# Gate and up weights loaded under the cell output, squares and logits in attention's tail, and eight unread products ahead of the first expert tile

## The chip, the cores and the metric

One core of a Trainium2 chip runs the whole kernel. The metric is the device time of one execution in microseconds; several executions are timed, and their median is compared. Engines are named TensorE, VectorE, ScalarE, GpSimd and SP (SyncE); the profile calls the first four PE (its weight loads PEld), DVE, ACT and POOL.

## The reference, cut to what matters

A vision tower for 32 images of 96x96: 36 patch tokens, a class token and a second one give T = 38 tokens of E = 256 to an image, 1,216 tokens in all. After a recurrent cell (8 heads of a 32x32 state, 38 steps) follow causal attention with 16 heads and a mixture of 8 experts with two picks for each token.

```python
def _rmsnorm(x, w):
    return x * rsqrt(mean(x * x, -1) + EPS) * w

def _moe(x, w_router, wg, wu, wd):
    probs = softmax(x @ w_router)
    topw, topi = top_k(probs, 2)
    topw = topw / sum(topw)
    g = silu(einsum('td,xdh->txh', x, wg))
    u = einsum('td,xdh->txh', x, wu)
    eo = einsum('txh,xhd->txd', g * u, wd)
    return einsum('txd,tx->td', eo, combine(topw, topi))

h = x + cell(layernorm(x))
n = layernorm(h)
hh = n + attention(_rmsnorm(n, g1))
y = h + hh + _moe(_rmsnorm(hh, g2))
```

The hidden width of an expert is 704. All arithmetic that the change touches is in 4-byte floats.

## The kernel before, in words

The work is a row of stages, each a function with its own block of instructions for every engine; at a block's end all engines wait for one another. The stages are `front_stage` (tokens, keys, values, betas), `scan_stage` (the recurrence, 38 steps), `cell_output_stage` (L683), `rotary_stage` (L870), `attention_stage` (L920), `router_stage` (L1132) and `experts_stage` (L1376). `build` (L1566) allots the tiles: a tile is given back when the `Mem` that made it closes. So `kbd` and `qbd`, the recurrence's keys and queries, live in `cell`, and the expert weights `wg`, `wu` and `wd` in `experts`, which opens only after attention's tiles have gone. Tokens stand in NT = 10 tiles of 128.

`cell_output_stage`: SP issues one store of zeros (L713); ScalarE, TensorE and VectorE make the cell's output, its product with W_out, the norms and their transposes.

`attention_stage`: 16 pairs of images go through a software pipeline of 18 cycles. Then comes the tail: for each of ten token tiles TensorE makes two products with `wo` (L1044), alternating between two banks, and VectorE adds them to `xh_all` (L1126), which is now hh of the reference. After the last of them VectorE adds hh to `h_all` for the final residual (L1129, ten instructions). SP loads twelve small router constants at the stage's start.

`router_stage`: SP issues sixteen loads of the gate and up weights, 704 KB each (L1177), and one of all down weights, 6,144 KB (L1178). ScalarE squares each token tile with an accumulated sum (L1228), takes the root (L1230), VectorE inverts it (L1259) and scales the rows by it and by g2 (L1264). Each tile is then transposed on TensorE (L1196), copied by ScalarE (L1236), multiplied with `w_router` (L1204) and copied by VectorE (L1269). ScalarE then issues ten stores of the scaled rows to `x_rows` in device memory (L1241), waits for the chain's second step and makes the Exp (L1243). VectorE goes on alone with a chain of small dependent steps, each waiting for the one before (`then`): softmax, the two best experts (`chosen`), ranks by two TensorE products (L1214, L1215), running totals by eight scans (L1308), places, and a table by twenty TensorE products (L1219), which VectorE turns into `of_slot` (L1363). GpSimd waits for that and for all ten x_rows stores and gathers the first two tiles of sorted tokens (L1372).

`experts_stage`: TILES = 26 tiles of 128 sorted slots. For each: two transposes of the tokens (L1439), a copy on ScalarE (L1498), gate and up products (L1461: two halves of 352 columns, two banks, two chunks, each product in two passes, 16 in all), Silu on ScalarE (L1514), the product with up on VectorE (L1530), transposes (L1452), copies (L1505, L1507) and the down product (L1474). TensorE runs the transposes and the down product of one tile around the gate and up products of the next. Rows scattered to `y_rows` are read back at the end, weighted, added to `h_all` (L1562) and stored.

The waits that the change moves around are these:

```python
pool.wait_ge(places_ready, 1)        # router, GpSimd
pool.wait_ge(x_out, 16 * NT)
pe.wait_ge(w_in, 16 * 2 * EXPERTS)   # experts, TensorE
turn_x(0, 0, 1)
```

## Time and profile before

| what | value |
|---|---|
| median of 3 runs | 831.32 us (829.9 to 835.07) |
| the profiled execution | 826.59 us, its span 824.5 us |
| mean granted TensorE clock | 0.906 of full |
| PE busy | 643.9 us (78%) |
| DVE, ACT, POOL busy | 366.4, 289.8, 370.5 us |
| HBM read, written | 76.24 MB, 13.50 MB |

Times in the rows below are microseconds from the span's start. A busy TensorE is not one at its peak, since the ends of matmuls are modelled. In brackets behind a row stands how long its engine sat idle before it and what ended that.

### The profile page before, as it was taken

What the parts mean: (1) busy time and instruction counts of PE and PEld (TensorE: products, weight loads), DVE (VectorE), ACT (ScalarE), POOL (GpSimd) and SP (SyncE); (2) the same over time, 40 slices, a digit from 0 to 9 for tenths busy, and PEclk for the clock granted to TensorE, in tenths of its full rate; (3) what the DMA queues carried; (4) which work ended last, traced back from release to release, by engine and by line L of the source; (5) the groups of instructions that cost most, each with busy time, mean ns of one, the idle gap of its engine ahead of it and who ended that gap; (6) DMA issues with size and microseconds to landing.
All of it is one profiled execution on the core that took longest, in us unless ns stands there. A gap on an engine that the chain in (4) does not pass through costs nothing. (4 is left out here: it accounts for less than half of the span.)

```text
span 824.5 us, 13329 instructions
## 1 busy us (share of the span) xinstructions
PE 643.9 (78%) x4600; PEld 409.5 (50%) x4601; DVE 366.4 (44%) x759; ACT 289.8 (35%) x603; POOL 370.5 (45%) x350
## 2 busy tenths in 40 slices
PE   5988758777888775669688888440899999999991
PEld 3645423333333332447467767330566676676760
DVE  2577746455655564543367674546111111111114
ACT  1444435454555554640054543310222222222220
POOL 3567559777989886003666660001122222222110
PEclk9999969899999999769899999655899999999996
DMA  8356279999999991000000000596000000000006
GB/s 305 105 149 157 80 173 230 217 216 213 216 221 219 205 212 34 17 1 1 20 1 2 0 0 0 219 441 283 20 30 27 33 21 31 26 32 30 25 1 191
DMA packets 47028, 90.73 MB, mean 110 GB/s; under 512 B 17733, under 2 KB 35302, under 8 KB 41992
## 3 DMA queue, kind: packets, MB, share of 16 engines
q1 hardware_dynamic: 43048, 82.94, 37.5%
q0 software_dynamic: 2496, 5.91, 2.3%
q10 hardware_dynamic: 1440, 1.31, 0.5%
q8 instruction: 26, 0.43, 0.3%
q14 instruction: 18, 0.15, 0.1%
HBM read 76.24 MB, written 13.50 MB: 109 GB/s over the span
## 5 line engine op out<-in xcount | busy, mean ns | idle before, releaser
L557 POOL TENSOR_TENSOR new_state<-beta,state 128x1024 f32<-128x1024 f32 x76 | 178.7, 2364 | 34.6 <-DMA beta<-beta_rows 23.7
L603 DVE TENSOR_TENSOR new_state<-new_state,ps 128x1024 f32<-128x1024 f32 x76 | 92.8, 1221 | 88.1 <-PE ps L635 45.5
L564 ACT ACTIVATE state<-new_state 128x1024 f32<-128x1024 f32 x76 | 80.3, 1057 | 102.4 <-DVE new_state L603 102.4
L1372 POOL DMA_INDIRECT x_tile<-x_rows,token_and_pick_of_slot x26 | 26.8, 1032 | 184.2 <-PE ps L1439 104.9
L1530 DVE TENSOR_TENSOR hidden<-ps,gate 128x352 f32<-128x352 f32 x52 | 27.3, 524 | 143.6 <-ACT gate L1514 143.6
L635 PE MATMUL ps<-delta,keys_turned 32*128 32x256 f32 x608 | 57.4, 445 | 34.8 <-DVE delta L598 34.6
L1474 PE MATMUL ps<-expert_wd,hiddenT 128*128 (+1 forms) x312 | 76.8, 388 | 1.0 <-ACT hiddenT L1507 1.0
L1461 PE MATMUL ps<-expert_wg,xT_tile 128*128 x208 | 71.5, 467 | 0.6 <-ACT xT_tile L1498 0.6
L1461 PE MATMUL ps<-expert_wu,xT_tile 128*128 x208 | 70.7, 463 | 0.0
L1474 PEld LDWEIGHTS ps<-expert_wd,hiddenT 128*128 128x128 f32 (+1 forms) x312 | 55.1, 189 | 15.5 <-issue 9.9
L635 PEld LDWEIGHTS ps<-delta,keys_turned 32*128 32x128 f32 x608 | 27.1, 192 | 71.4 <-issue 70.5
L1430 POOL DMA_INDIRECT y_rows<-y_tile,token_and_pick_of_slot x26 | 26.3, 1013 | 76.8 <-DVE y_tile L1536 76.8
L1514 ACT ACTIVATE gate<-ps 128x352 f32<-128x352 f32 x52 | 24.1, 463 | 90.1 <-PE ps L1461 90.1
L617 PE MATMUL ps<-state,keys_by_group 128*32 128x256 f32 x608 | 51.3, 411 | 0.0
L1461 PEld LDWEIGHTS ps<-expert_wu,xT_tile 128*128 128x128 f32 x208 | 40.0, 192 | 22.6 <-issue 1.0
L979 POOL TENSOR_TENSOR k_masked<-k_rot,head_mask_t 128x304 f32<-128x304 f32 x64 | 50.8, 823 | 0.0
L625 PE MATMUL ps<-state,queries_by_group 128*32 128x256 f32 x608 | 49.4, 398 | 1.8 <-ACT state L564 1.2
L1461 PEld LDWEIGHTS ps<-expert_wg,xT_tile 128*128 128x128 f32 x208 | 38.0, 193 | 18.0 <-issue 1.7
L1505 ACT ACTIVATE hiddenT<-ps 128x640 f32<-128x640 f32 x26 | 18.3, 704 | 79.0 <-PE ps L1452 79.0
L915 POOL TENSOR_TENSOR q_rot<-rope_cos,rope_sin 128x304 f32<-128x304 f32 x8 | 6.7, 833 | 69.2 <-DVE rope_sin L905 69.2
L200 PE MATMUL ps<-tok_w,tok_x 128*128 128x256 f32 x120 | 31.2, 415 | 6.6 <-DMA tok_w<-in_tok_W 6.4
L1536 DVE COPY y_tile<-ps 128x256 f32<-128x256 f32 x26 | 11.0, 424 | 54.1 <-PE ps L1474 54.1
(215 smaller groups left out, 1091.4 us busy)
## 6 DMA issues: line engine op xcount, KB each, us to landing
beta<-beta_rows SPq DMA_DIRECT2D x38, 1024.0 KB, 15.8
expert_wd<-in_wd SPq DMA_DIRECT2D x1, 6144.0 KB, 35.0
expert_wg<-in_wg SPq DMA_DIRECT2D x8, 704.0 KB
expert_wu<-in_wu SPq DMA_DIRECT2D x8, 704.0 KB
beta_rows<-betas SPq DMA_DIRECT2D x40, 128.0 KB, 2.2
tok_x<-in_xT SPq DMA_DIRECT2D x10, 384.0 KB, 4.8
y_picks<-y_rows SPq DMA_DIRECT2D x10, 256.0 KB, 5.2
v_rows<-v_parts SPq DMA_DIRECT2D x10, 192.0 KB, 2.1
```

The source lines that it names most:

```text
L200: mm = pe.matmul(ps[:, XW + i % 2, 0:E], x[:, i % RING, c, :], w[:, c, :], start=(c == 0), stop=(c == DC - 1))
L557: pool.tensor_tensor(Tb[a][:], beta[t % AHEAD][:, HALF * W * a:HALF * W * (a + 1)], S[a][:], ALU.mult).then_inc(t_ready[a], 1)
L564: act.activation(S[a][:], Tb[a][:], ACT.Tanh).then_inc(s_ready[a], 1)
L603: dve.tensor_tensor(tb, tb, ps[:, U:U + HALF, W * a:W * a + W], ALU.subtract).then_inc(a_ready[a], 1)
L617: mm = pe.matmul(ps[32 * b:32 * b + 32, R + a, 0:W], columns(kbd, t, HALF * a + b), S[a][:, W * b:W * b + W], start=False, stop=True)
L625: mm = pe.matmul(ps[32 * b:32 * b + 32, O, W * a:W * a + W], columns(qbd, t, HALF * a + b), S[a][:, W * b:W * b + W], start=True, stop=True)
L635: mm = pe.matmul(ps[:, U + b, W * a:W * a + W], kts[rows, t % 2, a, :], D[a][rows, :], start=True, stop=True)
L979: mul = pool.tensor_tensor(km[:, s, c, k], keys.broadcast_to([P, HG, T]), mask.broadcast_to([P, HG, T]), ALU.mult)
L1372: pool.indirect_dma_start(x[:, t % 2], None, x_rows, bass.IndirectOffsetOnAxis(ap=of_slot[:, 0, t:t + 1], axis=0), bounds_check=NT * P - 1 ...
L1461: mm = pe.matmul(ps[:, bank + k, 0:HALF], xT[:, s, i * P:(i + 1) * P], w[:, ds(e, 1), i, k * HALF:(k + 1) * HALF].rearrange("q a n -> q (a ...
L1474: mm = pe.matmul(ps[:, Y, 0:E], hT[0:w, 1 - s, j, :], wd[0:w, ds(e, 1), j, :].rearrange("q a n -> q (a n)"), start=(j == 0), stop=(j == FULL))
L1530: dve.tensor_tensor(h[:, s, k * HALF:(k + 1) * HALF], ps[:, U + k, 0:HALF], g[:, s, k * HALF:(k + 1) * HALF], ALU.mult).then_inc(h_ready, 1)
```

## The change

The gate and up weights get a place of their own, `space`, which the recurrence's keys, queries and the front's ring of inputs use first; their sixteen loads are issued by SP in `cell_output_stage`. `th` and `sq` of that stage share a tile with `qr` and `kr`. In attention's tail TensorE, between the row products, transposes each tile of hh and multiplies it with `wrg`, the router's weights scaled by g2; ScalarE squares it and copies its transpose; all logits stay in one bank. A first Sqrt of an unread value stands at the end of ScalarE's pairs in attention, and a first Exp of unread values behind the router's Sqrt. The logits, made of unscaled rows, are scaled by `rr` in one instruction in the router, the rows for x_rows by ScalarE after the Exp and without g2, which the expert stage puts into its copy of the transposed tokens. The eight scans become one scan over 80 elements whose factor restarts it for each expert. Behind the table's products TensorE makes eight products of 512 columns that nobody reads. The additions to `h_all` move to the start of VectorE's part of the expert stage, and the host hands over g2 by column and the scan's factors.

```diff
@@ cell_output_stage, SP
             sp.wait_ge(zero_ready, 1)
             last = y_rows.rearrange("(k n q) e -> q k n e", k=TOPK, q=P)[:, :, NT - 1]
             sp.dma_start(last, zero[:].rearrange("q (k e) -> q k e", k=1).broadcast_to([P, TOPK, E])).then_inc(emptied, 16)
+            for e in range(EXPERTS):
+                for t, src in zip(expert_w, ("wg", "wu")):
+                    sp.dma_start(t[:, e], d[src][e]).then_inc(expert_in, 16)
             sp.wait_ge(emptied, 16)
@@ attention_stage, TensorE
             cycles(pe, cycle)
             pe.wait_ge(at_out, PAIRS)
-            for i in range(NT):
+            def rows(i):
                 if i >= 2:
                     pe.wait_ge(hh_ready, i - 1)
                 for e in range(EC):
                     mm = pe.matmul(ps[:, WO[i % 2], 0:E], atT[:, e, i * P:i * P + P], wo[:, e, :],
                                    start=(e == 0), stop=(e == EC - 1))
                 mm.then_inc(wo_done, 1)
+            def turn(i):
+                pe.wait_ge(hh_ready, i + 1)
+                if i >= 2:
+                    pe.wait_ge(ht_out, i - 1)
+                for e in range(EC):
+                    mm = pe.transpose(ps[:, HT[i % 2], e * P:(e + 1) * P], xh_all[:, i, e * P:(e + 1) * P], ident[:])
+                mm.then_inc(ht_done, 1)
+            def logits(i):
+                pe.wait_ge(ht_out, i + 1)
+                for e in range(EC):
+                    mm = pe.matmul(ps[:, LOGITS, EXPERTS * i:EXPERTS * (i + 1)], hT[:, i % 2, e], wrg[:, e],
+                                   start=(e == 0), stop=(e == EC - 1))
+                mm.then_inc(l_done, 1)
+            pe.wait_ge(wr_ready, EC)
+            for i in range(NT + 2):
+                if i < NT:
+                    rows(i)
+                if i >= 2:
+                    logits(i - 2)
+                if 1 <= i <= NT:
+                    turn(i - 1)
@@ attention_stage, ScalarE
                 cycle(c, c % 2, False)
+            act.activation(first_sqrt[:], hmask[:, 0:1], ACT.Sqrt)
+            act.wait_ge(p_ready, PAIRS)
+            squares = sc[:].rearrange("q s h t -> q s (h t)")
+            for i in range(NT):
+                act.wait_ge(hh_ready, i + 1)
+                act.activation(squares[:, i % 2, 0:E], xh_all[:, i], ACT.Square, accum_out=ss[:, i:i + 1]).then_inc(ss_ready, 1)
+                act.wait_ge(ht_done, i + 1)
+                if i >= 2:
+                    act.wait_ge(l_done, i - 1)
+                act.activation(hT[:, i % 2].rearrange("q c n -> q (c n)"), ps[:, HT[i % 2], 0:E], ACT.Copy).then_inc(ht_out, 1)
@@ attention_stage, VectorE
             cycles(dve, cycle)
+            dve.wait_ge(router_in, 16 * len(later))
+            for e in range(EC):
+                dve.tensor_scalar(wrg[:, e], wr[:, e], g2[:, e:e + 1], None, ALU.mult).then_inc(wr_ready, 1)
             for i in range(NT):
                 dve.wait_ge(wo_done, i + 1)
                 dve.tensor_tensor(xh_all[:, i], ps[:, WO[i % 2], 0:E], xh_all[:, i], ALU.add).then_inc(hh_ready, 1)
-            for i in range(NT):
-                dve.wait_ge(hh_ready, i + 1)
-                dve.tensor_tensor(h_all[:, i], xh_all[:, i], h_all[:, i], ALU.add).then_inc(r_ready, 1)
@@ router_stage, SP
         @block.sync
         def _(sp):
-            for e in range(EXPERTS):
-                for t, src in ((wg, "wg"), (wu, "wu")):
-                    sp.dma_start(t[:, e], d[src][e]).then_inc(w_in, 16)
             sp.dma_start(wd[:], d["wd"]).then_inc(wd_in, 16)
@@ router_stage, TensorE
             pe.wait_ge(c_in, 16 * len(const))
-            def turn(p, s, first):
-                pe.wait_ge(xf_ready, p + 1)
-                if not first:
-                    pe.wait_ge(xt_out, p - 1)
-                for c in range(EC):
-                    mm = pe.transpose(ps[:, s, c * P:(c + 1) * P], xf[:, p, c * P:(c + 1) * P], ident[:])
-                mm.then_inc(xt_done, 1)
-            def logits(p, s, first):
-                pe.wait_ge(xt_out, p + 1)
-                if not first:
-                    pe.wait_ge(l_ready, p - 1)
-                for c in range(EC):
-                    mm = pe.matmul(ps[:, 2 + s, 0:EXPERTS], xp[:, s, c, :], wr[:, c, :], start=(c == 0), stop=(c == EC - 1))
-                mm.then_inc(l_done, 1)
-            turn(0, 0, True)
-            for p in range(NT):
-                if p + 1 < NT:
-                    turn(p + 1, (p + 1) % 2, p < 1)
-                logits(p, p % 2, p < 2)
             pe.wait_ge(chosen_ready, 1)
             moving = chosen[:].rearrange("q p e -> q (p e)")
             pe.matmul(ps[:, 4, 0:NT * EXPERTS], before[:], moving, start=True, stop=True).then_inc(rank_done, 1)
...
                 mm = pe.matmul(ps[:, 6, 0:2 * TILES], rows[:, c], value[:, c].rearrange("q v t -> q (v t)"),
                                start=(c == 0), stop=(c == PICKS - 1))
             mm.then_inc(table_done, 1)
+            pe.wait_ge(w_in, 16 * 2 * EXPERTS)
+            for _ in range(IDLE_PRODUCTS):
+                pe.matmul(ps[:, 7, :], allones[:], wg[:, 0, 0, 0:512], start=True, stop=True)
@@ router_stage, ScalarE
         @block.scalar
         def _(act):
-            for t in range(NT):
-                if t >= 2:
-                    act.wait_ge(ss_ready, t - 1)
-                act.activation(junk[:, t % 2], hh[:, t], ACT.Square, accum_out=ss[:, t:t + 1]).then_inc(ss_ready, 1)
             act.wait_ge(ms_ready, 1)
             act.activation(rm[:], ms[:], ACT.Sqrt).then_inc(rm_ready, 1)
-            def out(p, s, first):
-                act.wait_ge(xt_done, p + 1)
-                if not first:
-                    act.wait_ge(l_done, p - 1)
-                act.activation(xp[:, s].rearrange("q c n -> q (c n)"), ps[:, s, 0:E], ACT.Copy).then_inc(xt_out, 1)
-            ring(act, out, NT)
+            act.activation(first_exp[:], valid[:], ACT.Exp)
+            act.wait_ge(chain, 3)
+            act.activation(pb[:], lg[:], ACT.Exp).then_inc(e_ready, 1)
+            for t in range(NT):
+                act.activation(xf[:, t], hh[:, t], ACT.Copy, scale=rr[:, t:t + 1]).then_inc(xf_ready, 1)
             for t in range(NT):
                 act.wait_ge(xf_ready, t + 1)
                 act.dma_start(x_rows[t * P:(t + 1) * P], xf[:, t]).then_inc(x_out, 16)
-            act.wait_ge(chain, 2)
-            act.activation(pb[:], lg[:], ACT.Exp).then_inc(e_ready, 1)
@@ router_stage, VectorE
             dve.tensor_scalar(ms[:], ss[:], 1.0 / E, EPS_RMS, ALU.mult, ALU.add).then_inc(ms_ready, 1)
             dve.wait_ge(rm_ready, 1)
             dve.reciprocal(rr[:], rm[:]).then_inc(rr_ready, 1)
             dve.wait_ge(rr_ready, 1)
             dve.wait_ge(c_in, 16 * len(const))
-            def scaled(p):
-                dve.scalar_tensor_tensor(out=row(xf, p), in0=row(hh, p), scalar=rr[:, ds(p, 1)], in1=g2[:],
-                                         op0=ALU.mult, op1=ALU.mult).then_inc(xf_ready, 1)
-            def logits(p, s):
-                dve.wait_ge(l_done, p + 1)
-                dve.tensor_scalar(row(lg, p), ps[:, 2 + s, 0:EXPERTS], 1.0, None, ALU.mult).then_inc(l_ready, 1)
-            with dve.Fori(0, NT) as p:
-                scaled(p)
-            with dve.Fori(0, NT // 2) as i:
-                for s in range(2):
-                    logits(2 * i + s, s)
             def each(t):
                 return t.rearrange("q (p a) -> q p a", a=1).broadcast_to([P, NT, EXPERTS])
-            dve.wait_ge(l_ready, NT)
+            then(dve.tensor_tensor(lg[:], ps[:, LOGITS, 0:NT * EXPERTS].rearrange("q (p e) -> q p e", e=EXPERTS), each(rr[:]),
+                                   ALU.mult))
             then(dve.tensor_reduce(red[:, 0], lg[:], AX.X, ALU.max))
             then(dve.tensor_tensor(lg[:], lg[:], each(red[:, 0]), ALU.subtract))
...
             then(dve.reciprocal(red[:, 0], red[:, 3]))
             then(dve.tensor_tensor(comb[:], pb[:], chosen[:], ALU.mult))
             then(dve.tensor_tensor(comb[:], comb[:], each(red[:, 0]), ALU.mult))
-            then(dve.memset(ones_row[:], 1.0))
             dve.wait_ge(rank_done, 2)
-            then(dve.tensor_copy(totals[:], ps[:, 5, 0:NT * EXPERTS].rearrange("q (p e) -> q p e", e=EXPERTS)))
-            for e in range(EXPERTS):
-                then(dve.tensor_tensor_scan(inc[:, :, e], ones_row[:], totals[:, :, e], 0.0, ALU.mult, ALU.add))
+            tile_totals = ps[:, 5, 0:NT * EXPERTS].rearrange("q (p e) -> q p e", e=EXPERTS)
+            dve.tensor_copy(totals[:], tile_totals)
+            then(dve.tensor_copy(by_expert[:], tile_totals.rearrange("q p e -> q e p")))
+            then(dve.tensor_tensor_scan(until[:].rearrange("q e p -> q (e p)"), restart[:], by_expert[:].rearrange("q e p -> q (e p)"),
+                                        0.0, ALU.mult, ALU.add))
...
                 [P, EXPERTS, n_starts]), ALU.is_gt))
             then(dve.tensor_reduce(cnt[:], cmp[:], AX.X, ALU.add))
-            then(dve.tensor_tensor_scan(end[:], ones_row[:, 0:EXPERTS], cnt[:], 0.0, ALU.mult, ALU.add))
+            then(dve.tensor_tensor_scan(end[:], allones[:, 0:EXPERTS], cnt[:], 0.0, ALU.mult, ALU.add))
             then(dve.tensor_tensor(first[:], end[:], cnt[:], ALU.subtract))
...
@@ experts_stage, ScalarE and VectorE
                 act.wait_ge(xt_done, t + 1)
                 if not first:
                     act.wait_ge(gu_done, 2 * t - 2)
-                act.activation(xT[:, s], ps[:, XT, 0:E], ACT.Copy).then_inc(xt_out, 1)
+                for c in range(EC):
+                    cp = act.activation(xT[:, s, c * P:(c + 1) * P], ps[:, XT, c * P:(c + 1) * P], ACT.Copy, scale=g2[:, c:c + 1])
+                cp.then_inc(xt_out, 1)
...
+            for t in range(NT):
+                dve.tensor_tensor(r[:, t], hh[:, t], r[:, t], ALU.add).then_inc(sum_ready, 1)
+            dve.wait_ge(sum_ready, NT)
             half = [None]
             for c in range(4):
@@ build
+        space = m.sb("keys_queries_or_expert_weights", [P, 2 * EXPERTS * EC * HID])
+        wg, wu = (space[:, EXPERTS * EC * HID * i:EXPERTS * EC * HID * (i + 1)].rearrange(
+            "q (e c n) -> q e c n", e=EXPERTS, c=EC) for i in range(2))
...
-                kbd = cell.sb("keys_by_group", [P, T, B8, B4, NH_CELL])
-                qbd = cell.sb("queries_by_group", [P, T, B8, B4, NH_CELL])
+                kbd, qbd = (space[:, T * E * i:T * E * (i + 1)].rearrange("q (t b n h) -> q t b n h", t=T, b=B8, n=B4)
+                            for i in range(2))
+                x_ring = space[:, 2 * T * E:2 * T * E + RING_X * DC * P].rearrange("q (s c n) -> q s c n", s=RING_X, c=DC)
...
-            wg, wu = (experts.sb(n, [P, EXPERTS, EC, HID]) for n in ("expert_wg", "expert_wu"))
```

## Rows read from the trace of the kernel before

**Rows 1.** DMA busy tenths in the page's 40 slices
```profile
DMA  8356279999999991000000000596000000000006
```

**Rows 2.** Waits from 505 to 585 us: engine line waited for: us, times, longest
```profile
POOL x_tile L1372 <- DMA x_rows<-xh_all: 79.0, 1, 79.0
```

**Rows 3.** Timeline, end of attention: start us, us, engine, line, operation, idle before
```profile
510.41 8.90 PE L1044 MATMUL ps<-wo_t,attnT 128*128 128x256 f32 x40 [0.53 <-ACT attnT L1058]
...
519.69 3.43 DVE L1129 TENSOR_TENSOR h_all<-xh_all,h_all 128x256 f32<-128x256 f32 x10
...
523.42 0.42 ACT L1228 ACTIVATE hh_squares<-xh_all 128x256 f32<-128x256 f32 x1 [13.06 <-PEq L59]
...
527.33 0.19 ACT L1228 ACTIVATION_READ_ACCUMULATOR hh_squares<-xh_all 128x1 f32 x1
...
527.53 1.28 ACT L1230 ACT_TABLE_LOAD   x1
...
528.83 0.21 ACT L1230 ACTIVATE hh_rms<-hh_ms 128x10 f32<-128x10 f32 x1
```

**Rows 4.** Timeline, router to the first tokens: same columns
```profile
541.78 4.82 ACTq L1241 DMA_DIRECT2D x_rows<-xh_all  x10
...
547.93 0.27 ACT L1243 ACTIVATE router_probs<-logits 128x80 f32<-128x80 f32 x1
...
548.30 0.23 DVE L1284 TENSOR_REDUCE router_red<-router_probs 128x10 f32<-128x80 f32 x1 [4.34 <-ACT router_probs L1243]
...
554.01 0.24 DVE L1306 COPY tile_totals<-ps 128x80 f32<-128x80 f32 x1
...
554.29 1.68 DVE L1308 TENSOR_TENSOR_SCAN until_tile<-ones_row,tile_totals 128x10 f32<-128x10 f32 x8
...
566.29 0.40 PE L1219 MATMUL ps<-value_of_pick,row_of_pick 128*128 128x52 bf16 x5 [0.34 <-DVE row_of_pick L1345]
...
568.93 0.19 DVE L1363 CAST token_and_pick_of_slot<-slot_places 128x52 int32<-128x52 f32 x1
...
573.24 1.30 POOL L1372 DMA_INDIRECT x_tile<-x_rows,token_and_pick_of_slot  x1 [79.03 <-DMA x_rows<-xh_all]
...
578.29 0.66 PE L1439 MATMUL ps<-ident,x_tile 128*128 128x128 f32 x2 [11.61 <-PEq L59]
```

**Rows 5.** Chain that ended last, first expert tiles: start us, us
```profile
579.52 6.91 PE ps L1461 x16
...
587.62 0.85 PE ps L1452 x6
...
597.21 4.74 PE ps L1461 x16
...
601.95 0.22 PE ps L1439 x2
...
602.17 2.79 PE ps L1474 x12
```

**Rows 6.** Windows: busy by engine and count, granted clock, DMA share, GB/s
```profile
530.00:535.00 5.00, 4.58 (x20) 3.73 (x21) 4.24 (x12) 1.54 (x4) 0.00 (x0) 0.50 1.03 429
...
582.00:584.00 2.00, 2.00 (x6) 1.25 (x5) 0.00 (x0) 0.00 (x0) 0.00 (x0) 0.65 0.01 2
...
333.00:369.00 36.00, 23.87 (x85) 17.05 (x86) 19.03 (x75) 23.09 (x77) 0.00 (x0) 0.69 0.02 8
```

**Rows 7.** Timeline: eight weight loads, three scaled copies
```profile
499.25 0.86 PEld L1005 LDWEIGHTS ps<-ident,probs 128*128 128x128 f32 x8 [0.21 <-ACT probs L1079]
...
359.79 0.96 ACT L737 ACTIVATE xnT<-ps,g_t 128x128 f32<-128x128 f32 x3
```

**Rows 8.** DMA queues from 556 to 568 us: packets, MB, share of 16 engines
```profile
q1 hardware_dynamic: 105, 5.16, 99.6%
...
q10 hardware_dynamic: 104, 0.09, 2.2%
```

**Rows 9.** DMA queues from 568 to 572.2 us: same columns
```profile
q10 hardware_dynamic: 680, 0.61, 42.1%
```

93 lines of the change are left out of this document (51 added, 42 removed).

## The prediction

> **What bounds the kernel now.** The page's slices come first: DMA works at nine tenths through the recurrence, is empty from slice 17 to 25 (about 330 to 520 us) and goes up again at slice 26 [rows 1]. So the expert weights, loaded at the start of the router, have an empty stretch ahead of them. The list of waits says who suffers: GpSimd's first gather of tokens stood 79 us and was released by the x_rows store, not by the router's arithmetic [rows 2]. The timeline then gives the path. Attention's output product runs 8.90 us; behind it VectorE adds h_all for 3.43 us, to 523.12, and only then the stage ends and the router's squares begin at 523.42 [rows 3]. Squares, a table load for Sqrt (527.53), scaled rows, transposes and logits in ten rounds, the ten x_rows issues of 4.82 us and one more table load fill the time up to 548.30, where VectorE takes up the Exp. From there one serial VectorE chain reaches the slot table at 569.12 (568.93 + 0.19). The gather starts only at 573.24, 4.1 us later, because x_rows shares the DMA engines with 17.6 MB of weights; TensorE's first transposes come at 578.29 [rows 4]. From there the chain is TensorE alone: the first tile's gate/up products took 6.91 us, later ones 4.74, and the second tile's transposes stand at 587.62 [rows 5]. All the change's effect has to fall between 510.41 and 587.62.
>
> **Weights under the cell output.** 16 DMAs leave the router's SP queue and stand in the cell output's, behind the zero store; the down weight, 17th in its queue before, becomes the first. The cell output has DMA at 8 GB/s over 333 to 369 us [rows 6], and 11.5 MB (2 x 8 x 256 x 704 words of 4 bytes) at the 429 GB/s of the router's window [rows 6] are 27 us: from 334 to about 361, inside the stage. Behind them on SP stand only the stage's own end and, from 405, attention's 13 small constant loads. Cost taken: 0; bounds 0 and the full slowing priced under the rivals. Alone this would buy at most the 4.1 us of the gather's wait, but without it the shortened router would wait for all the loads.
>
> **Attention's tail.** Per token tile the tail now also has two transposes, a ScalarE square and copy, and the logit products (two passes for each of two halves). TensorE's warm prices: a pair of transposes 0.22 [rows 5]; a pass of 8 columns is a weight load, 0.86/8 = 0.107 [rows 7]. Ten tiles: 8.90 + 10×0.22 + 40×0.107 = 15.4. ScalarE needs about 0.95 a tile (a square 0.42 [rows 3], a copy near 0.4, waits) and VectorE 0.45, both under TensorE's 1.54, so they are covered until the last two tiles, where a copy of about 0.55 with its handover is bare each time: 16.5 in all. The tail ends at 510.41 + 16.5 = 526.9 against 523.12: +3.8. Bounds: 14.5 if the loads slip under the row products, 18.5 if each tile shows a handover of 0.2. The Sqrt table load (1.28 + 0.21) lies on ScalarE between 510.4 and 511.9, under the first row product; bare it would cost 0.5 once. The ten h_all additions (3.43) go to VectorE's start in the expert stage, where its first gate product is due some 3.9 us after TensorE starts: hidden, at worst 0.5.
>
> **Router head.** From the tail's end to VectorE's step after Exp: stage end 0.30 (523.12 to 523.42), mean of squares 0.23, Sqrt 0.24 without its load, Exp table load with first_exp 1.51, Exp to VectorE 0.37 (547.93 to 548.30) [rows 3, 4]; the reciprocal, product, maximum and subtraction beside it are 4×0.27 = 1.08 and hide. Sum 2.65: the step at 548.30 moves to 526.9 + 2.65 = 529.55.
> The trace has the Sqrt load start at 527.53, right behind the read that ended at 527.52 [rows 3]. The Trainium skill, "ScalarE: Activation LUTs", section "What ACT_TABLE_LOAD costs", says that a switch costs a drain of about 1.38 us beside the load; by that the Exp would be 1.38 later and the total 808.5. No such gap stands in this row, so the sum does without it.
>
> **VectorE's chain.** 548.30 to 569.12 is 20.82. Eight scans of 10 (1.68, and a memset of 0.1) become one more copy and one scan of 80. The copy of 80 took 0.24; a scan of 80 isn't in the trace: at least 0.24, at most eight times the busy part of a scan of 10, 1.4 [rows 4]. I take 0.3, near the copy, as these instructions hardly grow with size: a saving of 1.3 (bounds 0.2 and 1.4). The slot table is done at 529.55 + 19.5 = 549.05, its products on TensorE 2.43 ahead (566.69 against 569.12 [rows 4]), at 546.6.
>
> **Two arms to the first tokens.** GpSimd's: the gather needs the slot table (549.05) and x_rows. ScalarE scales ten tiles behind Exp, 0.5 each (the scaled copy of half a row took 0.32 [rows 7], the square of a row 0.42 [rows 3]), from 529.45 to 534.5, and issues ten stores in 4.82 [rows 4], until 539.3. The down weight (8 x 768 x 256 words, 6.29 MB, at 429 GB/s) starts about 528.2 and ends at 542.8; meanwhile packets of the two queues alternate, 105 against 104 [rows 8], so few x_rows packets pass: 0.07 of 1.31 MB. The rest at 0.61 MB in 4.2 us [rows 9] lands at 551.3 at the latest, and the gather starts between 549.1 and 551.3. From its start to TensorE was 5.05 us (573.24 to 578.29): 554.1 to 556.3.
> TensorE's: the eight products (512 columns, two passes each) start when the table's products end. A pass of 352 columns took 4.74/16 = 0.296 warm, so 0.431 here and 6.90 for 16. But the clock there is at 1.2 GHz (0.50 of full [rows 6]). Before, it rose near 583.4 (0.65 as a mean over 582 to 584 [rows 6]), after TensorE had worked 3.9 us on the products, or 5.1 since the first transposes. With that the products lose 1.95 to 2.55: 9.15, to 555.8, and with 0.45 for the stage end (0.30) and the first weight load TensorE starts tokens at 556.3. This arm is last; with a late x_rows it is a tie.
>
> **First tile.** At 2.4 GHz 6.91 becomes 4.74, the transposes save 0.3, and the two scaled copies cost 0.25 more than one copy (2×0.32 against 0.38): 9.33 (578.29 to 587.62) becomes 7.1, so 563.4. In later tiles the longer copy lies on ScalarE beside the down products of 2.79 us [rows 5]: 0.
>
> **Sum.** The running difference is +3.8 at the tail's end (526.9 for 523.12), -18.75 at the step behind Exp (529.55 for 548.30), -20.1 at the slot table (549.05 for 569.12), -22.0 at the first tokens (556.3 for 578.29) and 563.4 - 587.62 = -24.2 at the second tile, from where on nothing changes. The profiled execution took 826.59 us for its span of 824.5; minus 24.2 that is 802.4. The median of the runs is 831.32, 4.7 above it (829.9 the lowest), and I subtract from the median: **807.1 us**.
>
> **The rivals.**
> - GpSimd's arm last: the clock rises at once and the products end at 553.6; TensorE starts at 554.1: 805. For it: x_rows may land before 549. Against: the clock took at least 3.9 us.
> - x_rows last: lands 2 to 5 us after 551.3, 809 to 812. For: it was last before [rows 2], and its packets alternate with the down weight's. Against: 11.5 MB no longer stand ahead.
> - The eight products don't lift the clock, so that the change doesn't do what it says: 13.8 instead of 9.15, and the first tile cold as before: +6.9, 814. For: TensorE was 4.58 of 5.00 busy in the router with no rise [rows 6]. Against: those were transposes and 8 columns; long streams did lift it at 583.4.
> - The tail falls to 1.2 GHz: all its passes double, at most +15: 822. For: the same window. Against: in the tail more than half of the time is 256-column rows.
> - The other side: the load slows the cell output. It covers 27 of the stage's 36 us; to be worth 24.2 us, VectorE's and ScalarE's instructions must take 90% longer while it runs, and doubled they cost 27: 834. For: nothing but that no such load lay there. Against: under 429 GB/s the router's VectorE did ten 128x256 scalings and two small steps in 4.24 us [rows 6], 0.42 or less each, where an h_all addition of that size took 0.34 with no load [rows 3]: at most 24% more, and another operation.
>
> **How the numbers follow.** Chances: forecast 0.55, GpSimd's arm 0.12, x_rows 0.13, cold products 0.08, cold tail 0.06, slowed cell output 0.04, none of these 0.02. The likeliest is 807.1. Tail 14.5 to 18.5, scan, and the runs' own spread (829.9 to 835.07) give 803 to 811; with the neighbours and the cold products 801.5 to 814 holds 8 in 10. About 1% (8.3 us) is what a measurement of this kernel can tell from no change. All cases but the slowed cell output and half of the unnamed end below 823, so faster 0.94, same 0.03, slower 0.03.
>
> **What would show it.** Right: q1 at some 400 GB/s from 334 to 361 with the cell output's instructions unchanged; a tail of 16 to 17 us at clock 1.00; the Exp some 2.3 us behind the tail; x_rows landing near 550; the products' first five or so passes at 0.85 and the rest at 0.43, ending 9 us behind the table; first tile's products near 4.7. Wrong: a DMA as the gather's releaser well after the slot table, a tail at 0.50, products of 13.8, or a cell output longer than 33 us from tanh to the last turn.

## The result and the profile after

The changed kernel takes 805.97 us as the median of four runs (798.58 to 809.55), beside 832.29 us (829.9 to 835.07, also four runs) for the kernel before: a ratio of 0.967, 95% interval 0.959 to 0.976. The forecast was 807.1 us. Its profiled execution took 802.72 us for a span of 800.9; the one before 826.59 us for 824.5. The spans differ by 23.6 us.

All positions below are given behind the first product of attention's output (510.41 us before, 511.10 after), since the stages ahead of it end a few us earlier or later from one execution to the next. The stretch from there runs to the transposes with which TensorE opens the second expert cycle (L1452 before, L1451 after). They turn the first tile's gated products, though the prediction and the expectations call them the second tile's transposes; it is the same instruction in every kernel. The stretch shrinks from 77.21 to 53.12 us: 24.1 us less, where 24.2 was forecast.

The page's slices after the change (tenths of busy time, granted clock in tenths, GB/s; 40 slices of 20 us). The DMA row answers to [rows 1]:

```profile
PEclk9999979999999999678969999977999999999995
DMA  8256359999999994490000000064001000001106
GB/s 314 93 154 160 99 139 220 217 214 224 232 222 213 209 219 104 166 418 16 1 16 2 1 0 0 0 244 157 20 31 33 22 28 32 20 33 31 27 1 196
```

Slice 18, counted from one (340 to 360 us) and empty before, now moves 418 GB/s: the gate and up weights are under the cell output. Of the weights only the down load is left behind attention, in slices 27 and 28.

DMA queues of the changed kernel from 332 to 362 us (packets, MB, share of 16 engines), and then, by line, what ran from 331 to 364 us (shapes, count, busy us, mean ns, idle before):

```profile
q1 hardware_dynamic: 2575, 11.80, 97.4%
```

```profile
L743 ACT ACTIVATE xnT<-ps,g_t 128x128 f32<-128x128 f32 x18 | 5.7, 461 | 4.7 <-PE ps L811 4.6
...
L829 DVE SCALAR_TENSOR_TENSOR cell<-tanh_squares_or_q_k_rot 128x256 f32<-128x256 f32 x10 | 4.2, 425 | 3.7 <-ACT tanh_squares_or_q_k_rot L727 3.7
```

The same two groups before the change, from 334 to 367 us, on the empty DMA engines:

```profile
L737 ACT ACTIVATE xnT<-ps,g_t 128x128 f32<-128x128 f32 x18 | 5.7, 461 | 4.3 <-PE ps L805 4.2
...
L823 DVE SCALAR_TENSOR_TENSOR cell<-o_tanh,o_squares 128x256 f32<-128x256 f32 x10 | 4.2, 424 | 3.7 <-ACT o_tanh L721 3.7
```

461 against 461 ns and 425 against 424: 11.8 MB at 393 GB/s beside these engines cost them nothing.

The timeline at the end of attention and in the router's head (start us, us, engine, line, operation, idle before); it answers to [rows 3, 4]:

```profile
511.06 1.28 ACT L1119 ACT_TABLE_LOAD   x1
...
511.10 1.99 PE L1056 MATMUL ps<-wo_t,attnT 128*128 128x256 f32 x8 [0.53 <-ACT attnT L1094]
...
512.78 0.42 ACT L1124 ACTIVATE scores<-xh_all 128x256 f32<-128x256 f32 x1 [0.23 <-DVE xh_all L1175]
...
527.00 0.61 PE L1071 MATMUL ps<-w_router_scaled,hhT_tile 128*128 128x8 f32 x4 [0.47 <-ACT hhT_tile L1128]
...
528.13 0.21 ACT L1248 ACTIVATE hh_rms<-hh_ms 128x10 f32<-128x10 f32 x1 [1.19 <-DVE hh_ms L1269]
528.36 1.28 ACT L1249 ACT_TABLE_LOAD   x1
...
530.13 0.23 DVE L1283 TENSOR_REDUCE router_red<-router_probs 128x10 f32<-128x80 f32 x1 [0.71 <-ACT router_probs L1251]
...
533.99 9.45 ACTq L1256 DMA_DIRECT2D x_rows<-x_rows_scaled  x3
```

The tail ends at 527.61, after 16.5 us. The first table load ends at 512.34, ahead of the first square; the second starts 0.02 us behind the root. Where VectorE takes up the Exp is 19.03 us behind the first product, 37.89 before. The last line is the one new stall: the last three token stores take ScalarE's queue 9.45 us to issue, where ten took 4.82 [rows 4].

The timeline from the scan to the second expert cycle, which answers to [rows 4, 5]:

```profile
536.01 0.32 DVE L1306 TENSOR_TENSOR_SCAN until_by_expert<-scan_restart,totals_by_expert 128x80 f32<-128x80 f32 x1
...
546.91 8.29 PE L1243 MATMUL ps<-ueries_or_expert_weights,all_ones 128*128 128x512 f32 x16
...
549.33 0.19 DVE L1362 CAST token_and_pick_of_slot<-slot_places 128x52 int32<-128x52 f32 x1
...
551.61 1.30 POOL L1371 DMA_INDIRECT x_tile<-x_rows,token_and_pick_of_slot  x1 [56.72 <-DVEq L62]
...
556.81 0.41 PE L1438 MATMUL ps<-ident,x_tile 128*128 128x128 f32 x2 [1.61 <-PEq L62]
...
558.03 5.00 PE L1460 MATMUL ps<-ueries_or_expert_weights,xT_tile 128*128 x16 [0.81 <-ACT xT_tile L1498]
...
564.22 0.85 PE L1451 MATMUL ps<-ident,hidden 128*128 128x128 f32 x6 [0.98 <-DVE hidden L1531]
```

These rows show which of the two arms to the first tokens is last. The eight products end at 555.20, and TensorE then stands 1.61 us until 556.81. GpSimd's arm is last: its first gather starts 2.1 us behind the slot table, and from there to TensorE are 5.20 us. The releaser that the gather's row names had been done for 2.1 us, so it was another: the stores. Their queue from 544 to 552 us (packets, MB, share) has nearly all of their 1,440 packets:

```profile
q10 hardware_dynamic: 1359, 1.23, 44.2%
```

The last of them ended at 550.33, 1.28 us ahead of the gather. Next, the clock (windows: busy by engine, granted clock, DMA share, GB/s):

```profile
511.00:528.00 17.00, 15.56 (x100) 13.91 (x100) 4.32 (x11) 9.43 (x33) 0.00 (x0) 1.00 0.01 1
...
548.00:549.00 1.00, 1.00 (x3) 0.48 (x2) 0.84 (x5) 0.00 (x0) 0.00 (x0) 0.50 0.68 234
549.00:550.00 1.00, 1.00 (x3) 0.40 (x3) 0.86 (x6) 0.00 (x0) 0.00 (x0) 0.85 0.07 26
```

The tail has 1.00 throughout. In the products the clock rises from 1.2 to 2.4 GHz at 549.3, 2.4 us after they began, where the forecast had 3.9 to 5.1. The first tile's gate and up products take 5.00 us for 6.91 before.

### The profile page after: what moved, and what is told of

Its sections match the earlier page's. It is cut to its first block and busy times, and to the rows that moved or that the text cites. A ratio compares the mean times of both kernels' runs of the same rounds, so it can differ in the third digit from the quotient of the medians.

```text
span 800.9 us, 13292 instructions
## 1 busy us (share of the span) xinstructions
PE 643.5 (80%) x4616; PEld 407.2 (51%) x4617; DVE 361.3 (45%) x735; ACT 300.2 (37%) x641; POOL 369.9 (46%) x350
## 3 DMA queue, kind: packets, MB, share of 16 engines
q10 hardware_dynamic: 1440, 1.31, 0.5%
## 5 line engine op out<-in xcount | busy, mean ns | idle before, releaser
L1460 PE MATMUL ps<-ueries_or_expert_weights,xT_tile 128*128 x416 | 127.6, 460 | 0.8 <-ACT xT_tile L1498 0.8
L567 ACT ACTIVATE state<-new_state 128x1024 f32<-128x1024 f32 x76 | 80.3, 1057 | 100.7 <-DVE new_state L606 100.7
L1460 PEld LDWEIGHTS ps<-ueries_or_expert_weights,xT_tile 128*128 128x128 f32 x416 | 77.0, 190 | 39.8 <-issue 1.2
L1429 POOL DMA_INDIRECT y_rows<-y_tile,token_and_pick_of_slot x26 | 26.3, 1013 | 76.8 <-DVE y_tile L1537 76.8
L1515 ACT ACTIVATE gate<-ps 128x352 f32<-128x352 f32 x52 | 24.1, 463 | 88.2 <-PE ps L1460 88.2
L620 PE MATMUL ps<-state,ueries_or_expert_weights 128*32 128x256 f32 x608 | 50.7, 407 | 0.0
L628 PE MATMUL ps<-state,ueries_or_expert_weights 128*32 128x256 f32 x608 | 48.9, 394 | 1.8 <-ACT state L567 1.2
L990 POOL TENSOR_TENSOR k_masked<-tanh_squares_or_q_k_rot,head_mask_t 128x304 f32<-128x304 f32 x64 | 50.2, 815 | 0.0
L921 POOL TENSOR_TENSOR tanh_squares_or_q_k_rot<-rope_cos,rope_sin 128x304 f32<-128x304 f32 x16 | 13.0, 833 | 68.5 <-DVE rope_sin L911 68.5
L203 PE MATMUL ps<-tok_w,ueries_or_expert_weights 128*128 128x256 f32 x120 | 31.9, 423 | 6.0 <-DMA tok_w<-in_tok_W 5.5
L1109 ACT ACTIVATE v_blocks<-ps 64x256 f32<-64x256 f32 x32 | 12.1, 378 | 64.6 <-PE ps L1035 64.5
L601 DVE TENSOR_TENSOR delta<-ps,same_head 128x256 f32<-128x256 f32 x76 | 31.8, 418 | 6.8 <-PE ps L620 6.6
```

What stands on the lines that cost most here:

```text
L203: mm = pe.matmul(ps[:, XW + i % 2, 0:E], x[:, i % RING, c, :], w[:, c, :], start=(c == 0), stop=(c == DC - 1))
L567: act.activation(S[a][:], Tb[a][:], ACT.Tanh).then_inc(s_ready[a], 1)
L601: dve.tensor_tensor(blocks(D[a][:]), blocks(ps[:, R + a, 0:W]), mask[:].rearrange("q (h i) -> q h i", i=1).broadcast_to([P, NH_CELL, NCELL ...
L620: mm = pe.matmul(ps[32 * b:32 * b + 32, R + a, 0:W], columns(kbd, t, HALF * a + b), S[a][:, W * b:W * b + W], start=False, stop=True)
L628: mm = pe.matmul(ps[32 * b:32 * b + 32, O, W * a:W * a + W], columns(qbd, t, HALF * a + b), S[a][:, W * b:W * b + W], start=True, stop=True)
L990: mul = pool.tensor_tensor(km[:, s, c, k], keys.broadcast_to([P, HG, T]), mask.broadcast_to([P, HG, T]), ALU.mult)
```

## The experiments

Each kernel is the changed one with one edit, unless said otherwise. The columns: where VectorE takes up the Exp, the first gather, the first token transposes, and the end of the stretch, all in us behind the first product of attention's output, from one profile each; then how long the unread products and the first tile's gate/up products took; then the median time and its ratio to the kernel before on the same chip.

| kernel | Exp | gather | tokens | stretch | products | gate/up | median us | ratio (95%) |
|---|---|---|---|---|---|---|---|---|
| before | 37.89 | 62.83 | 67.88 | 77.21 | none | 6.91 | 832.29 | |
| changed | 19.03 | 40.51 | 45.71 | 53.12 | 8.29 | 5.00 | 805.97 | 0.967 (0.959 to 0.976) |
| changed, second | 19.03 | 40.69 | 45.71 | 53.12 | 8.53 | 5.00 | 800.54 | 0.963 (0.960 to 0.965) |
| changed, third | 19.03 | 40.49 | 45.75 | 53.17 | 8.30 | 5.00 | 802.1 | 0.962 (0.957 to 0.967) |
| early load only | 37.91 | 59.66 | 64.88 | 73.94 | none | 6.62 | 827.02 | 0.997 (0.993 to 1.001) |
| late gate and up | 19.02 | 46.08 | 63.02 | 73.19 | 9.66 | 7.50 | 819.32 | 0.987 (0.977 to 0.997) |
| no products | 19.03 | 40.2 | 45.23 | 55.44 | none | 7.54 | 807.15 | 0.969 (0.960 to 0.978) |
| sixteen products | 21.98 | 42.29 | 55.57 | 62.99 | 16.36 | 5.00 | 812.12 | one run |
| down load after rows | 19.02 | 39.35 | 44.86 | 52.28 | 8.59 | 5.00 | 803.16 | 0.966 (0.957 to 0.974) |
| down in eight, six products | 19.03 | 39.35 | 44.55 | 53.57 | 6.87 | 6.60 | 802.18 | 0.965 (0.961 to 0.969) |
| down in eight, eight products | 21.80 | 42.52 | 48.45 | 55.88 | 9.40 | 5.00 | 803.3 | 0.962 (0.958 to 0.967) |
| no early table loads | 19.98 | 40.3 | 47.02 | 54.44 | 9.80 | 5.00 | 799.77 | one run |

**The early load alone.** The kernel before, with the 16 loads in the cell output and the places of the tiles that this needs, and nothing else of the change.

```diff
 # cell output, SP, behind the zero store; taken out of the router
+            for e in range(EXPERTS):
+                for t, src in zip(expert_w, ("wg", "wu")):
+                    sp.dma_start(t[:, e], d[src][e]).then_inc(expert_in, 16)
```

> The kernel before with only the loads of the gate and up weights moved under the cell output (and the tiles' places that this needs); squares, logits, scans and table loads as before, no products. Theory (in the kernel before the arithmetic was 4.1 us short of the loads): the slot table stays about 58.7 us behind the first row product, the gather starts 0.1 us behind it, the first tile is cold, the stretch from the first row product to the second tile's transposes falls from 77.2 to about 73.1 and the time by 4 us. Rival A (the load is what the gain comes from): stretch below 65, time below 820. Rival B (the load slows the cell output): the cell output, 33.3 us from its first square to the rotary stage's first product, becomes longer by several us and the time doesn't fall.

Its timeline from the slot numbers to the first tokens:

```profile
569.65 0.19 DVE L1364 CAST token_and_pick_of_slot<-slot_places 128x52 int32<-128x52 f32 x1
570.76 1.30 POOL L1373 DMA_INDIRECT x_tile<-x_rows,token_and_pick_of_slot  x1 [75.86 <-DVE token_and_pick_of_slot L1364]
...
575.98 0.66 PE L1440 MATMUL ps<-ident,x_tile 128*128 128x128 f32 x2 [8.58 <-PEq L60]
```

The gather is now released by the slot numbers, not by the stores. The stretch shrinks by 3.3 us. The 4.1 of the expectation was 0.8 too much: this gather starts 0.92 us behind the end of the cast that releases it (569.84 to 570.76), where 0.1 had been taken. The cell output took 33.20 us from its first square to the rotary stage's first product, 33.33 before: the load didn't slow it. The router's arithmetic, which takes as long as before, is the next limit.

**Gate and up loaded late.** The same 16 loads put back into the router, all else changed.

```diff
 # router, SP, ahead of the down load; taken out of the cell output
+            for e in range(EXPERTS):
+                for t, src in ((wg, "wg"), (wu, "wu")):
+                    sp.dma_start(t[:, e], d[src][e]).then_inc(w_in, 16)
```

> The gate and up weights are loaded in the router again, ahead of the down weight, as before; the rest of the change stands. Theory (17.6 MB of loads in the router are a second path of about 50 us, which the shorter arithmetic uncovers): x_rows lands about 49.8 us after the stage's start as before, the gather is released by it some 28 us behind the slot table, the first tokens come about 26 us later and the first tile is cold again: stretch near 80, time 831 to 835, no better than before the change. Rival (the loads are mostly hidden, and the squares and logits in the tail bring the gain): stretch at most 60, time below 813.

One of its waits from 530 to 590 us (waited for: us, times, longest) and two rows of its timeline:

```profile
PE ps L1243 <- DMA ueries_or_expert_weights<-in_wu: 14.8, 1, 14.8
```

```profile
551.81 1.30 POOL L1371 DMA_INDIRECT x_tile<-x_rows,token_and_pick_of_slot  x1 [62.27 <-DMA x_rows<-x_rows_scaled]
...
568.75 0.66 PE L1438 MATMUL ps<-ident,x_tile 128*128 128x128 f32 x2 [2.55 <-PEq L62]
```

Its queues from 528 to 551 us (packets, MB, share):

```profile
q1 hardware_dynamic: 1638, 8.22, 86.3%
q10 hardware_dynamic: 1440, 1.31, 16.4%
```

The stretch is 20.1 us longer than the changed kernel's, less than the theory had and far more than the rival's. The gather came only 5.6 us later than in the changed kernel, since the stores alternate with the small packets of the gate and up weights first (1638 packets for 8.22 MB, 5 KB each, and all 1440 packets of the stores through by 551). Two waits appear that the slow router had covered: TensorE's products wait 14.8 us for the weights, and from the gather to the tokens are 16.9 us, where 5.2 are usual: one of the first two gathers took 14.7 us to land, beside the down load. So the two halves of the change need each other: by the stretch, 3.3 us for the load alone, 4.0 for the rest alone, 24.1 together. The median of this kernel is 10.9 us below that of the kernel before, 6.9 more than its stretch explains (on this surplus see the account of the medians below).

**No products.**

```diff
-IDLE_PRODUCTS = 8
+IDLE_PRODUCTS = 0
```

> The eight products are left out. Measured from the first row product of attention's tail to the second tile's transposes (L1451), which is 53.1 us in the changed kernel. Theory (GpSimd's arm, held by x_rows, ends last, so the products cost nothing where they stand and only lift the clock): the first token transposes stay 5.2 us behind the gather's start, the first tile's 16 gate/up passes take about 6.9 us instead of 5.0, and the stretch becomes 55.3 to 55.8; the time rises by 2 to 3 us. Rival A (the products end last and hold the stage end): the transposes come 1 us or more sooner behind the gather and the stretch is at most 54.5. Rival B (the products don't lift the clock, it rises by itself): first tile 5.0, stretch 53.

Timeline and windows:

```profile
558.70 0.66 PE L1438 MATMUL ps<-ident,x_tile 128*128 128x128 f32 x2 [9.23 <-PEq L62]
560.17 7.54 PE L1460 MATMUL ps<-ueries_or_expert_weights,xT_tile 128*128 x16 [0.81 <-ACT xT_tile L1498]
```

```profile
559.00:561.00 2.00, 1.19 (x4) 0.59 (x3) 2.00 (x7) 1.59 (x3) 0.87 (x1) 0.50 0.00 0
```

At 1.2 GHz the first tile takes 2.5 us more for its products (7.54, where about 6.9 was expected) and 0.25 more for its transposes. The stretch is 55.44, 2.3 longer. The tokens come 0.5 earlier than in the changed kernel, 0.3 of it by an earlier gather: the products were not what they waited for. In the time the 2.3 us can't be told: the intervals overlap.

**Sixteen products.** The opposite edit.

```diff
-IDLE_PRODUCTS = 8
+IDLE_PRODUCTS = 16
```

> Sixteen unread products instead of eight. Theory (the stage end waits for the later of GpSimd's gathers and TensorE's products; eight ended about 1.2 us before GpSimd's): eight more at 0.86 us each end 6.9 us later, the first token transposes come about 51.5 us behind the first row product instead of 45.7 and the stretch is 58.5 to 59; the tile itself keeps its 5.0 us for the 16 passes. Rival (the products lie beside the gathers whatever their number): stretch 53.1.

Here the products are last: they end at 565.26 us, 0.45 ahead of the tokens, and these follow the router's root after 35.59 us, where they took 28.68: 6.9 later, as the theory had it. The stretch also grew by 2.9 us in the tail. The clock says why (windows):

```profile
508.00:510.00 2.00, 1.10 (x13) 0.67 (x11) 0.69 (x3) 0.35 (x2) 0.00 (x0) 0.83 0.00 0
...
514.00:516.00 2.00, 2.00 (x8) 1.64 (x6) 0.39 (x1) 0.78 (x3) 0.00 (x0) 0.50 0.00 0
516.00:518.00 2.00, 2.00 (x17) 1.90 (x16) 0.74 (x2) 0.78 (x3) 0.00 (x0) 0.96 0.00 0
```

It fell just ahead of the tail, where TensorE was 1.10 of 2.00 us busy, and came back at 516. That is the cold tail of the rivals, for some 6 us. The edit's products run behind it in time, and the same happened in one other kernel (below). What made it fall isn't shown: from 509 to 511 us, at the same place, the changed kernel's TensorE was 1.05 of 2.00 us busy and kept 1.00.

The gather started 0.91 us behind the slot numbers here, with the down load unaltered: the last packet of the stores came 20.99 us after that load was issued, where it was 22.45 in the changed kernel. How late the stores land varies by over a microsecond.

**The down load behind the token stores.**

```diff
 # router, SP, ahead of the down load
+            sp.wait_ge(x_out, 16 * NT)
```

> SP waits for all ten x_rows stores before it issues the down weight's load. Theory (x_rows packets alternate with the down weight's large packets, and that alone holds the gather 2.1 us behind the slot table): the ten stores are issued without the 8.4 us stall, land before 542, and the gather starts 0.1 us behind the slot table instead of 2.1; GpSimd's arm would then be done 2.0 us sooner, but the products end at their old place, so the first tokens come about 1.1 us sooner: stretch of 53.1 becomes 52.0. The down weight lands some 17 us after the stores, before its first use. Rival A (the profile names VectorE's end of stage as the gather's releaser; if it is that, not x_rows): the gather stays 2.1 us behind the slot table. Rival B (the down weight then comes too late): TensorE waits for a DMA before the first down product, stretch from there on longer by several us.

```profile
530.76 1.47 ACTq L1257 DMA_DIRECT2D x_rows<-x_rows_scaled  x3
...
543.83 8.59 PE L1244 MATMUL ps<-ueries_or_expert_weights,all_ones 128*128 128x512 f32 x16
...
547.37 1.30 POOL L1372 DMA_INDIRECT x_tile<-x_rows,token_and_pick_of_slot  x1 [55.55 <-DVE token_and_pick_of_slot L1363]
...
552.88 0.41 PE L1439 MATMUL ps<-ident,x_tile 128*128 128x128 f32 x2 [0.45 <-PEq L62]
```

In this timeline the stall is gone (1.47 us for three issues, 9.45 in the changed kernel) and the gather is released by the slot numbers, 0.92 us behind them. Now the products are last: they end at 552.42, 0.46 ahead of the tokens. So the two arms lie within about a microsecond of each other, and the stretch gains 0.84, not 1.1. No product waited for the down weights, whose last packet stood at 551.3. The time doesn't resolve the gain.

**The down load in eight DMAs, with six products.**

```diff
-            sp.dma_start(wd[:], d["wd"]).then_inc(wd_in, 16)
+            for e in range(EXPERTS):
+                sp.dma_start(wd[:, e], d["wd"][:, e]).then_inc(wd_in, 16)
...
-IDLE_PRODUCTS = 8
+IDLE_PRODUCTS = 6
```

> The down weight is loaded in eight DMAs, one for each expert, which makes its packets an eighth as long, and six products stand instead of eight. Theory (a queue's packets alternate one for one, so x_rows pays for the length of the other queue's packets, 1.8 us each time): x_rows now passes beside short packets and is in before the slot table, its last issues don't stall for 8.4 us, the gather starts 0.9 us behind the slot table as in the two kernels whose rows were in early (2.1 us in the changed kernel), the gathers meet no load any more, and the first token transposes come 44.4 us behind the first row product instead of 45.7; stretch 51.8 instead of 53.1. Rival (only the number of bytes ahead counts): gather and transposes where they were, stretch 53. The time's gain of about 1.3 us is too small for the timing to tell.

The queues of the changed kernel from 534 to 544 us (packets, MB, share), and of this one from 526 to 541 us:

```profile
q1 hardware_dynamic: 81, 3.98, 101.4%
q10 hardware_dynamic: 81, 0.08, 2.3%
```

```profile
q1 hardware_dynamic: 990, 5.43, 88.8%
q10 hardware_dynamic: 779, 0.72, 13.8%
```

81 packets of stores between 81 of the down load: one for one, 49 KB of weights to 1 KB of stores. The Trainium skill, "DMA: Bandwidth & Descriptors", section "Queues, rings and completion order", says that each DMA engine takes its queues in turn, a whole packet at a time; the trace agrees, 81 to 81. With packets of 5.5 KB, 779 packets of stores pass in 15 us, and the gather starts 0.91 us behind the slot numbers. The tokens come 1.16 us earlier. But the first tile lost 1.6 (windows):

```profile
549.00:551.00 2.00, 0.41 (x2) 0.20 (x2) 1.01 (x4) 0.42 (x2) 0.00 (x0) 1.00 0.01 2
551.00:553.00 2.00, 1.65 (x3) 1.16 (x4) 2.00 (x7) 1.49 (x2) 0.99 (x1) 0.55 0.00 0
```

Six products ended at 548.27, TensorE did 0.41 us of transposes in the 3.1 us up to the first gate/up product at 551.35, and the clock that they had lifted fell again: 6.60 us for 5.00. In the changed kernel the same gap is 2.8 us (555.20 to 558.03) and the clock stayed. There the products had run 5.9 us at the full clock, here 3.8; whether the longer gap or the shorter run decided isn't shown.

**The down load in eight DMAs, with all eight products**, and beside it the changed kernel a third time. The edit is the one above without its last two lines.

> The changed kernel with the down weights in one DMA per expert (eight DMAs of 0.75 MB) and all eight unread products kept. Theory: the split ends the stall of the token stores on the 48 KB packets of the down load, so the rows are in before the slot numbers and the first gather starts 0.9 us behind the slot table (slot cast at 38.23 us, gather at 39.35 us behind attention's first row product); the eight products, 8.3 to 8.6 us long, keep the clock up up to the first tile, whose gate and up products take 5.0 us where six products left 6.6. First token transposes at 44.5 to 45.0, second tile's transposes at 51.9 to 52.4 us behind the first row product (changed kernel 53.12, six products 53.57). Time 0.7 to 1.2 us under the changed kernel's beside it, a ratio to it of 0.9985 to 0.9991, which the runs' spread can hardly show; to the kernel before 0.961 to 0.967. Rival: the products end last (clock rise late, 9.8 us) and the turn comes at 46.0, no gain. Second rival: eight DMAs cost SP's queue or the later tiles what they save: the down products' first wait comes later than 60 us behind, and the time is no better or worse by over 1 us.

> The changed kernel once more, unaltered, beside the kernel with the down weights in eight DMAs. Theory: stretch from attention's first row product to the second tile's transposes 53.12 us as in the two profiles so far, first gather 2.1 to 2.5 us behind the slot cast, token stores' issues stalled by over 8 us; ratio to the kernel before 0.960 to 0.970. Rival: the stretch itself varies from profile to profile by over 0.5 us (the moment of the clock's rise in the eight products decides, and they end last).

```profile
551.29 9.40 PE L1244 MATMUL ps<-ueries_or_expert_weights,all_ones 128*128 128x512 f32 x16
...
561.17 0.41 PE L1439 MATMUL ps<-ident,x_tile 128*128 128x128 f32 x2 [0.48 <-PEq L62]
```

The first rival holds: the products took 9.40 and ended 0.48 ahead of the tokens, which come 26.65 us behind the Exp, where the changed kernel has 26.68. The gather missed its expectation too: it was released by the stores, 1.33 us behind the slot numbers and not 0.9, so the shorter packets only just bring the stores in. The stretch of 55.88 has 2.8 of a tail that began at half clock, as with sixteen products; less that it is 53.1. Nothing is gained, 0.962 against 0.962 beside it. Behind the stretch nothing is lost either: 237.0 us to the end, 236.7 to 237.4 in the changed kernel's profiles. The third profile of the changed kernel has 53.17, close to the 53.12 of the other two.

**The changed kernel again**, unaltered, to see what of its time varies.

> The changed kernel as it is, once more. Theory (the stretch from the first row product of attention's tail to the second tile's transposes has no luck in it, and the spread of the runs, 798.6 to 809.6, comes from the stages ahead of it, whose instructions the change leaves alone): stretch 53.1 within 0.5, while the tail's start, 511.1 in the first profile, moves by up to some us; median 803 to 808. Rival (the stretch itself varies, by where the clock rises under the eight products): stretch off by 1 us or more.

800.54 us here, below the expected 803, and 802.1 later, against 805.97 at first, with the stretch the same within 0.05 us. What varies lies mostly ahead of it: attention's first output product stood at 511.10, 506.76 and 512.53 us in the three profiles.

**No early table loads.** The two one-column activations that call the tables early are taken out.

```diff
-            act.activation(first_sqrt[:], hmask[:, 0:1], ACT.Sqrt)
...
-            act.activation(first_exp[:], valid[:], ACT.Exp)
```

> The unread Sqrt at the end of attention's pairs and the unread Exp in the router are left out, so that both table loads stand in the router's chain. Theory (a switch costs the load's 1.28 us and nothing else): the root comes 1.3 us later, the Exp 0.9 to 2.2 us later, by whether its load waits for the logits' subtraction; the step behind Exp moves from 19.0 us behind the first row product to between 19.9 and 21.3, and the stretch from 53.1 to at most 55.4. Rival (by the Trainium skill, ScalarE: Activation LUTs, What ACT_TABLE_LOAD costs, a switch costs 2.66 us with its drain): the step behind Exp between 22.6 and 24.

ScalarE's timeline, and under it TensorE's two rows in the same view:

```profile
523.69 1.28 ACT L1247 ACT_TABLE_LOAD   x1 [0.95 <-PEq L62]
524.99 0.21 ACT L1247 ACTIVATE hh_rms<-hh_ms 128x10 f32<-128x10 f32 x1
525.22 1.28 ACT L1249 ACT_TABLE_LOAD   x1
526.51 0.27 ACT L1249 ACTIVATE router_probs<-logits 128x80 f32<-128x80 f32 x1
...
543.67 9.80 PE L1242 MATMUL ps<-ueries_or_expert_weights,all_ones 128*128 128x512 f32 x16
...
553.92 0.41 PE L1436 MATMUL ps<-ident,x_tile 128*128 128x128 f32 x2 [0.45 <-PEq L62]
```

The Sqrt load now lies bare, but the step behind the Exp is only 0.95 us later: the Exp load, which starts 0.02 us behind the root, was as bare in the changed kernel, so taking out its early call makes it no barer: from the root to the Exp are 1.52 us, 1.64 with the call. The Sqrt load costs 1.06 net. The Trainium skill, "ScalarE: Activation LUTs", section "What ACT_TABLE_LOAD costs", puts a drain of about 1.38 us beside the load for every switch. The trace disagrees: the Exp load starts 0.02 us behind the end of the root, and each activation 0.01 to 0.02 us behind its load. The other 0.4 of the stretch is the products': 9.80 us, and last.

## Why the prediction came out as it did

- **Weights under the cell output, cost 0.** Held: same mean durations under 393 GB/s, and from the first square to the rotary's first product 33.15 us against 33.33.
- **Tail 16.5, to 526.9.** Held: 16.5, clock 1.00. The cold tail, given 0.06, did occur elsewhere, in two of the ten profiles with the new tail, for 2.8 to 2.95 us of the 15 that it was priced at.
- **Router head 2.65.** 2.52 (527.61 to 530.13), no gap at the table load.
- **VectorE's chain 19.5.** 19.39; the scan of 80 took 0.32, forecast 0.3.
- **"This arm is last."** Here the prediction missed. The products were to end last at 9.15 us; they took 8.29, since the clock rose 2.4 us into them, not 3.9 to 5.1, and began 0.4 us earlier. TensorE's arm was done 1.3 us before its forecast, and GpSimd's was last instead, by 1.16 us. In that arm the stores' last packet stood at 39.23 us behind the first product, which is 549.6 on the forecast's scale and inside its interval of 549.1 to 551.3. What the forecast left out is the time from a release to the gather: 0.92 us behind the slot numbers and 1.28 behind the stores' last packet, where at most 0.1 was taken. Both arms came out nearly equal in the sum, so the first tokens stood at 45.71 us behind the first product, forecast 45.9. That agreement is luck: the two misses hid each other. The tie was named, its winner was not.
- **First tile 7.1.** 7.41. Its gate and up products took 5.00, where the forecast took 4.74: that 0.26 is nearly all of the 0.3. The 4.74 is the chain's count of a later tile, taken from the end of the transposes before it; by the timeline such a tile has 4.90, so the clock did its part within 0.1.
- **From the profile to the median.** The spans give 23.6 us less and the stretch 24.1; the first medians differ by 26.3, those of the second and third comparison by 31.7 and 32.2. With medians of 800.54 and 802.1 the forecast of 807.1 was 5 to 7 us too high, so that it came within 1.1 us of the first is in part luck. Behind the stretch the profiles agree: 236.9 us before, 236.7 to 237.4 in the changed kernel. So the surplus lies ahead of it, where two stages vary. The recurrence, from GpSimd's first instruction on the state to the cell output's first square, took 218.2, 217.5 and 218.2 us in the changed kernel's three profiles and 220.2 before. Attention, from its first product of keys and queries to its first output product, took 104.6, 100.7 and 104.6 us, and 101.0 before. The one profile of the kernel before (826.59 us) was faster than each of its four runs in the first comparison (829.9 at least), so it can't tell how much of the surplus comes from the change; that stays open.

No kernel tried is measurably faster than the changed one. The down load behind the stores has the shortest stretch (52.28), 0.8 us less, a tenth of the 8.3 us that the prediction holds a measurement can tell.

## What to carry to other kernels

Moving a load and shortening the chain that covered it are one change: alone they gave 3.3 and 4.0 us of the stretch here, together 24.1, so price them by what is late next and not by their own rows. Where two arms end within a microsecond, forecast the end and not the winner, and look for the granted clock of each. A queue of small stores should not run beside one of 49 KB packets if somebody waits for the stores; here it cost no more than 0.84 us of the stretch, since the other arm was nearly as late.

## What the runs showed of the hardware

- The stores of 1 KB packets pass one for one with the packets of the other queue: 81 to 81 in 10 us, and ScalarE's queue stood 9.45 us in three issues; with the down load held back they took 1.47.
- An indirect gather began no sooner than 0.91 us behind the end of the VectorE instruction that releases it (0.92, 0.92, 0.91, 0.91 and 0.91 in the five kernels where the stores were in early enough), and, where the stores released it, 1.28 or 1.29 us behind their last packet in six profiles, 1.48 in the one with gate and up loaded late.
- The same eight products took 8.29, 8.30, 8.53, 8.59, 9.40, 9.66 and 9.80 us in seven profiles, by when the clock rose. Why it rose late in the last three was not settled.
- A clock once lifted can be lost: behind six products TensorE was nearly idle for 3.1 us, and the first tile's products were 1.6 us longer, at 0.55 of full clock from 551 to 553 us. Behind eight it was nearly idle for 2.8 us and kept it.
